# Cross attention: low halves on GpSimd, and a beginning in order of use

### What does this kernel compute?

```python
q = split(layernorm(x) @ Wq + bq)         # x: 128 x 512
k = split(ctx @ Wk + bk)                  # ctx: 2048 x 512
v = split(ctx @ Wv + bv)
logits = where(mask, q @ k.T / sqrt(32), -inf)
x = x + softmax(logits) @ v @ Wo + bo
```

### What was edited?

GpSimd computes all low halves of heads 0 to 11 and the even ones of heads 12 to 15, but for one; before, it computed four in all. At the start, each context block's splitting, keys and values stand together; the queries come sooner; the loads are issued in order of use, with the weights of the other groups after the shipments of the first group's keys. The output weight and the tables of the later stages are loaded after the last shipment of keys. The second half of the queries is shipped by SyncE instead of GpSimd, on semaphores of its own. TensorE's warming matmuls at the start are doubled.

```diff
 def low_by(a, k):
-    return "pool" if HURRY <= a < HURRY + 2 and k % 2 == 0 else "dve"
+    return "dve" if a >= H - HG and k % 2 or (a, k) == (H - 1, 2) else "pool"
 def cross_order():
     yield "weight", 0, 0
     yield "context", 0, 0
     yield "context", 0, 1
+    yield "weight", 2, 0
     yield "norm", 0, 0
+    yield from project("k", 0, 0)
     yield "context", 1, 0
     yield "context", 1, 1
-    yield from project("k", 0, 0)
+    yield from project("v", 0, 0)
     yield "latents", 0, 0
+    yield "masked", 0, 0
     yield "context", 2, 0
+    yield from project("k", 0, 1)
     yield "context", 2, 1
-    yield from project("k", 0, 1)
+    yield "queries", 0, 0
+    yield from project("v", 0, 1)
     yield "context", 3, 0
+    yield from project("k", 0, 2)
     yield "context", 3, 1
-    yield from project("k", 0, 2)
-    yield "weight", 2, 0
     yield from project("k", 0, 3)
-    yield "masked", 0, 0
-    yield "queries", 0, 0
-    yield "weight", 1, 0
-    yield from project("v", 0, 0)
-    yield "weight", 3, 0
-    yield from project("v", 0, 1)
     yield "score", 0, 0
     yield "score", 0, 1
     yield from project("v", 0, 2)
+    yield from project("v", 0, 3)
     yield "score", 0, 2
     yield "score", 0, 3
     yield "peak", 0, 0
-    yield from project("v", 0, 3)
+    yield "weight", 1, 0
+    yield "k_half", 1, 0
     yield "lanes", 0, 0
+    yield "k", 1, 0
     yield "score", 1, 0
     yield "score", 1, 1
-    yield "k_half", 1, 0
-    yield "k", 1, 0
+    yield from split("k", 1, 0)
     yield "score", 1, 2
     yield "score", 1, 3
-    yield from split("k", 1, 0)
     yield "peak", 1, 0
+    yield "weight", 3, 0
...
         @block.sync
             load_weight(0)
             load_context(0)
+            load_weight(2)
             sp.dma_start(x, x_dram).then_inc(x_in, 16)
-            load_context(1)
             sp.dma_start(bk_col[:], t["bk"]).then_inc(bias_in, 16)
             sp.dma_start(bq_col[:], t["bq"]).then_inc(bias_in, 16)
+            sp.dma_start(mask_words[MASK_LANE:MASK_LANE + 1, :], mask_dram).then_inc(mask_in, 16)
+            load_context(1)
+            sp.dma_start(wqo[:], t["wq"]).then_inc(wq_in, 16)
             load_context(2)
             load_context(3)
-            load_weight(2)
-            sp.dma_start(mask_words[MASK_LANE:MASK_LANE + 1, :], mask_dram).then_inc(mask_in, 16)
-            sp.dma_start(wqo[:], t["wq"]).then_inc(wq_in, 16)
-            load_weight(1)
-            load_weight(3)
-            sp.dma_start(bv_row[:], t["bv"].broadcast_to([P, D])).then_inc(row_in, 16)
-            sp.dma_start(bo_row[:], t["bo"].broadcast_to([P, D])).then_inc(row_in, 16)
             for kind, a, k in s.items:
                 if kind == "ship":
...
+                    if a == 0:
+                        load_weight((1, 3)[k])
+                        if k:
+                            sp.dma_start(bv_row[:], t["bv"].broadcast_to([P, D])).then_inc(row_in, 16)
+                            sp.dma_start(bo_row[:], t["bo"].broadcast_to([P, D])).then_inc(row_in, 16)
+                    if (a, k) == (G - 1, 1):
+                        sp.wait_ge(*s.full("queries", 1, 0))
+                        sp.dma_start(wqo[:], t["wo"]).then_inc(wo_in, 16)
+                        load_tables(sp)
                 elif kind == "queries":
                     if a == 1:
-                        sp.wait_ge(*s.full(kind, a, k))
-                        sp.dma_start(wqo[:], t["wo"]).then_inc(wo_in, 16)
-                        load_tables(sp)
+                        sp.wait_ge(q_lo, a + 1)
+                        ship_queries(nc.sync, a)
...
         @block.gpsimd
                 elif kind == "queries":
-                    pool.wait_ge(q_lo, a + 1)
...
                     if a == 0:
+                        pool.wait_ge(q_lo, a + 1)
+                        ship_queries(nc.gpsimd, a)
...
         @block.tensor
-            keep_clock(nc, psum["P"][BANKS["P"] - 1], identity[:], 13)
+            keep_clock(nc, psum["P"][BANKS["P"] - 1], identity[:], 26)
```

More of the change, by code:

```diff
@@ L478, in cross_attention @@
         wq_in, wo_in, norm_ready = sem("wq_in"), sem("wo_in"), sem("norm_ready")
-        q_hi, q_lo, q_in = sem("q_hi"), sem("q_lo"), [sem(f"q_in{i}") for i in range(HG)]
+        q_hi, q_lo, q_in = sem("q_hi"), sem("q_lo"), [[sem(f"q_in{a}_{i}") for i in range(HG)] for a in range(2)]
         k_in = [[sem(f"k_in{half}_{i}") for i in range(HG)] for half in range(2)]
@@ L506, in split_context, with ship_queries @@
             return ctxT[p][:, DC // 2 * half:DC // 2 * (half + 1), kc * BLOCK:(kc + 1) * BLOCK]
+        def ship_queries(queue, a):
+            for i in range(HG):
+                for lanes, p in enumerate((0, 0, 1)):
+                    queue.dma_start(q_lanes[lanes * DH:(lanes + 1) * DH, 8 * a + i:8 * a + 8:HG, :], q_parts[p][i * DH:(i + 1) * DH]).then_inc(q_in[a][i], 16)
         block = ctx.enter_context(nc.Block(no_gpsimd_drain=True))
@@ L616, in _ @@
                     out = bank(*item)
-                    pe.wait_ge(q_in[a % HG], SHIPPED * (a // 8 + 1))
+                    pe.wait_ge(q_in[a // 8][a % HG], SHIPPED)
                     pe.wait_ge(k_in[k // 2][a % HG], SHIPPED * (a // HG + 1))
@@ L751, in _ @@
                         for i in range(HG):
-                            act.wait_ge(q_in[i], SHIPPED)
+                            act.wait_ge(q_in[0][i], SHIPPED)
                     nc.scalar.copy(q_parts[0][:], q_full[:]).then_inc(q_hi, 1)
```

### What does the profiler show before the change?

How to read it: one execution, slowest core, us unless ns; L and a number is a source line. 1 busy time by engine, 2 the same in 40 slices (tenths; PEclk the granted TensorE clock), 3 DMA queues, 4 the chain that set the end, 5 groups by cost and what they waited for, 6 DMA issues and landing times.

```text
span 374.3 us, 7380 instructions; the slowest of 8 cores (365.3 to 374.3 us)
## 1 busy us (share of the span) xinstructions
PE 333.8 (89%) x2958; PEld 226.8 (61%) x2958; DVE 265.0 (71%) x446; ACT 200.5 (54%) x309; POOL 129.4 (35%) x79
## 2 busy tenths in 40 slices
PE   5679799999869999877789989999999997997993
PEld 5228746985659577755486744654555554554982
DVE  0676479979837999889513369556988999676753
ACT  2555047657626766569134424560778777574600
POOL 6034200005000002200017710880379999855001
PEclk9689899999969999969899999989999999999998
DMA  6999203419661034094099999977999999920000
GB/s 149 320 335 203 64 2 79 94 46 193 81 159 30 3 80 93 2 293 158 0 279 326 333 336 348 365 263 237 313 340 345 332 353 337 338 101 2 3 2 28
DMA packets 16644, 68.89 MB, mean 184 GB/s; under 512 B 3916, under 2 KB 4300, under 8 KB 10210
## 3 DMA queue, kind: packets, MB, share of 16 engines
q1 hardware_dynamic: 15698, 67.94, 59.1%
q0 software_dynamic: 912, 0.48, 0.6%
HBM read 61.37 MB, written 0.26 MB: 165 GB/s over the span
## 4 chain that ended last, share of the span: by engine, by line
PE 38%; DVE 7%; POOL 2%; issue 2%; ACT 1%; DVEq 0%
PE ma_psV L224 6%; PE sa_bank L224 4%; DVE halves L196 3%; PE ma_psY L53 2%; PE ma_quad L244 2%; PE ma_psY L55 2%; PE ma_psY L54 2%; PE ff_bank L224 2%; PE ma_psV L55 2%; PE ma_psV L54 2%; PE ma_psV L53 2%; PE ff_bank L53 1%; PE ff_bank L54 1%; PE ff_bank L55 1%; POOL halves L196 1%
## 5 line engine op out<-in xcount | busy, mean ns | idle before, releaser
L196 POOL TENSOR_TENSOR halves<-raw,halves 128x2048 bf16<-128x2048 f32 x13 | 63.4, 4892 | 32.8 <-ACT halves L184 32.8
L184 ACT CAST halves<-raw 128x2048 bf16<-128x2048 f32 x25 | 47.4, 1902 | 17.5 <-PE ma_psV L55 9.5
L737 ACT ACTIVATE xa_probs<-xa_psT 128x512 f32<-128x512 f32 x64 | 38.1, 599 | 33.9 <-PE xa_psT L636 33.2
L785 DVE TENSOR_REDUCE xa_row_max<-xa_psS 128x1 f32<-128x512 f32 x64 | 42.9, 685 | 11.5 <-PE xa_psS L624 10.8
L53 PE MATMUL xa_psP<-halves,context 128*128 128x128 bf16 x256 | 47.5, 227 | 0.0
L54 PE MATMUL xa_psP<-halves,context 128*128 128x128 bf16 x256 | 47.4, 227 | 0.0
L55 PE MATMUL xa_psP<-halves,context 128*128 128x128 bf16 x256 | 47.3, 227 | 0.0
L799 DVE TENSOR_TENSOR xa_pT<-xa_probs,xa_pT 128x512 bf16<-128x512 f32 x60 | 42.4, 709 | 0.2
L196 POOL TENSOR_TENSOR halves<-context,halves 128x2048 bf16<-128x2048 f32 x7 | 34.1, 4885 | 22.1 <-DVE ma_pT L1246 18.0
L739 ACT ACTIVATE xa_pT<-xa_psT 128x512 bf16<-128x512 f32 x60 | 35.7, 594 | 0.0
L624 PE MATMUL xa_psS<-xa_k_lanes,xa_q_lanes 97*128 97x512 bf16 x64 | 24.3, 389 | 11.6 <-DMA xa_k_lanes<-xa_k_hi 4.9
(11 more groups left out here) (238 smaller groups left out, 780.3 us busy)
## 6 DMA issues: line engine op xcount, KB each, us to landing
raw<-in_stream SPq DMA_DIRECT2D x32, 1024.0 KB, 14.2
context<-in_stream SPq DMA_DIRECT2D x16, 1024.0 KB, 14.0
xa_k_lanes<-xa_k_hi SPq DMA_DIRECT2D x64, 64.0 KB, 2.4
xa_k_lanes<-in_ctx SPq DMA_DIRECT2D x4, 512.0 KB, 10.0
xa_v_parts<-in_ctx SPq DMA_DIRECT2D x4, 512.0 KB, 13.2
xa_k_lanes<-xa_k_lo SPq DMA_DIRECT2D x32, 64.0 KB, 2.4
xa_wqo<-in_xattn_wq SPq DMA_DIRECT2D x1, 1024.0 KB, 15.4
xa_wqo<-in_xattn_wo SPq DMA_DIRECT2D x1, 1024.0 KB, 5.0
```

Of the source, the lines that this page charges most:

```text
L184: (self.nc.scalar.copy(hi, raw) if by == "act" else self.nc.gpsimd.tensor_scalar(hi, raw, 1.0, None, ALU.mult)).then_inc(self.high_done, 1)
L196: engine.tensor_tensor(lo, self.raw[i % self.slots], hi, ALU.subtract).then_inc(self.low_done[by], 1)
L737: ins = nc.scalar.activation(probs[:, k, :], src, ACT.Exp, scale=DH ** -0.5)
L785: nc.vector.tensor_reduce(row_max[:, a % 2, k:k + 1], src, AX.X, ALU.max).then_inc(s.sem_drained["S", "dve"], 1)
```

### How long did it take before?

| | |
|---|---|
| time, median of 3 runs | 373.16 us (371.28 to 374.25) |
| profiled execution, its time | 376.06 us |
| span of the slowest core (core 6), which the profile shows | 374.3 us |
| spans of the cores, 0 to 7 | 367.5, 367.8, 365.3, 367.1, 366.2, 369.2, 374.3, 372.0 us |
| TensorE, VectorE, ScalarE, GpSimd busy | 89%, 71%, 54%, 35% of the span |
| cross attention | about the first 175 us |

### What was predicted before the run?

Up to about 140 us TensorE was taken to set cross attention's pace, but for three hindrances: 373.2 us less 5 (keys), 2.5 (low halves) and 2 (start), about 364 us, range 357.5 to 371; chance 0.81 of over 1% faster.

### Faster or slower?

New time over old: 0.9949, so faster.

The changed kernel takes 371.75 us (median of 20 runs) against 373.88 us for the kernel before in the same runs: ratio 0.9949, 95% interval 0.9924 to 0.9973. It is faster by half a per cent, about 2 us, where about 9 us were forecast. The profiled execution took 370.76 us; its cores span 363.0, 365.1, 366.9, 363.9, 365.1, 368.7, 368.7 and 369.0 us, and the profile shows core 7.

What follows compares the result with a forecast made beforehand.

Steps and rivals of the forecast that it cites:

- the stall of the keys: 100 to 112 us, slowest core: TensorE waits 4.9 us for key lanes; late tables lower the time by some 5 us at most.
- the new order of the beginning: At the start, TensorE waits 2.6 us for query lanes, 8.0 us for context; gap-filling values and sooner queries win 2 us.
- The last heads: 140 to 165 us: VectorE busy 23.16 of 25 us; low halves moved to GpSimd win 2 to 3 us.
- the 1.33 us: GpSimd's expected time for each low half it takes over, 5.3 us for a head lasting about 8 us.
- The forecast danger: Matmul of the values: 55 late low halves cost about 0.25 us waiting each, taking all gains, to about 377 us.

### Why was the prediction wrong?

The main cause: the change wins about 3 us in the last six heads by moving the low halves to GpSimd, and no other part of it was seen to win time by itself; the stall of the keys, counted as 5 us, was worth nothing, and the new order of the beginning, which was to win 2 us more, wins none and costs part of those 3 us. With the order of the beginning put back and all else as changed, the kernel took 369.67 us, ratio 0.9884 (0.9843 to 0.9926) to the kernel before, against 0.9949 (0.9924 to 0.9973) for the whole change. These intervals just touch, so the cost of the beginning rests on the traces as well. With all else changed but the low halves left on VectorE, the ratio was 0.9982 (0.9955 to 1.0009).

**The stall of the keys, counted as 5 us: this step failed.** The prediction took a wait of 4.9 us for key lanes on the slowest core, and the slow clock behind it, and put them down as time won, since most other cores ended some 5 us earlier. With the output weight and the tables moved behind the last keys and nothing else changed, the stall was on no core of the profile, and the kernel took 372.6 us against 372.66 us, ratio 0.9999 (0.9974 to 1.0024). The prediction took the 5 us off the median of 373.2 us, but the stall was read in an execution of 376.06 us, 2.9 us above that median, on two cores of eight. There the stalls lengthened heads 1 to 9 by 1.8 us on the mean of the cores (75.9 against 74.1 us); over the other executions on record the mean span of a core is 367.2 us before and 367.4 us with the late tables, so what the profile caught is hardly what most executions pay. The time of eight cores is, besides, that of the last one, and the beginning scatters the cores by 3 to 8 us in the profiled executions, so that another core ends late: in the profile with the late tables the slowest took 370.8 us without a stall. How often the stall strikes no trace shows, as each kernel has one.

**The last heads, forecast 2 to 3 us: the mechanism was right.** VectorE sets the pace there, and without most of its low halves heads 10 to 15 took 33.5 us instead of 36.6 us on the mean of the cores, when the beginning was left as it was. In the changed kernel they took 34.9 us. TensorE's waits for row maxima in these heads (130 to 172 us), in the kernel before and in the one with only its beginning put back, are the same on all eight cores of each to 0.1 us:

```profile
PE xa_psS L624 <- DVE xa_row_max L785: 3.4, 3, 1.9
PE xa_psS L630 <- DVE xa_row_max L791: 1.0, 3, 0.5
```

That is 2.4 of the 3.1 us. TensorE's granted clock from 134 to 171 us rose too, from 0.90 to 0.95 on the cores before to 0.92 to 1.00, which the prediction did not count. GpSimd's low half took 1.167 us, not the 1.33 us of four of them before. The forecast danger, low halves that come too late for the values, cost TensorE in the changed kernel 1.2 to 2.1 us in all in two or three waits on GpSimd, in the last heads, and nothing in heads 1 to 9, which take 74.1 us with either engine.

**What the prediction did not see: three parts of the change are one.** GpSimd's low halves alone made the kernel slower, 376.09 us (ratio 1.0079), because GpSimd was also issuing the second half of the queries: 6.3 us in which it computed nothing, and for which TensorE waited 5.5 us for a low half. So the queries had to leave GpSimd. And with the queries on SyncE but the tables in head 3 as before, the keys stood behind both, and the kernel took 382.57 us (ratio 1.0249). The late tables bring nothing by themselves; they make the other two possible. The prediction priced each part as if it stood alone. The Trainium skill says of this, on the page "DMA: Bandwidth & Descriptors", section "Issuing engines are not separate DMA queues", that initiating DMAs on several engines at once saves only the time it takes to initiate the DMA, usually small beside the DMA itself. The trace agrees as to what is saved, but here it is not small: twelve issues of 0.53 to 0.54 us each came to 6.3 us, and head 3 took 16.1 us with them on GpSimd against 9.9 us without.

**The beginning, forecast 2 us: this step failed.** The queries do come sooner, and the first score is issued at 32.3 to 34.4 us instead of 38.0 to 40.4 us. But ScalarE's first exponential is no sooner: 55.7 us on the mean against 52.4 us, and in the other profiles 55.1 and 55.2 us with the new beginning against 52.8 to 55.0 us with the old one. The keys of the second group were put ahead of the scores of head 1, and the weights that they need now load behind twelve shipments and are split behind the row maxima. ScalarE and VectorE on the slowest core of the changed kernel, both weights, and the first exponential that waits for the second:

```profile
40.26 1.47 ACT L729 CAST halves<-xa_pT 128x1536 bf16<-128x1536 f32 x1
51.34 1.46 ACT L729 CAST halves<-xa_probs 128x1536 bf16<-128x1536 f32 x1
56.48 0.60 ACT L745 ACTIVATE xa_probs<-xa_psT 128x512 f32<-128x512 f32 x1 [3.67 <-DVE halves L784]
```

```profile
43.61 1.75 DVE L784 TENSOR_TENSOR halves<-xa_pT,halves 128x1536 bf16<-128x1536 f32 x1
54.61 1.75 DVE L784 TENSOR_TENSOR halves<-xa_probs,halves 128x1536 bf16<-128x1536 f32 x1
```

TensorE stands for 3.5 to 4.6 us on every core until the first of these subtractions ends, and then has the clock at its lower level for part of the next 15 us (0.74 between 40 and 60 us). The head that follows makes some of it up. With both weights loaded behind the context and split before the last values, the weight's wait was gone, head 1 began 2.4 us sooner than in the changed kernel, and the ratio was 0.9911 (0.9873 to 0.9949). That interval overlaps the changed kernel's, so the time alone does not show it; the mean span of a core, 363.4 against 366.3 us in another session, points the same way. Even so it was not shown to be faster than the old beginning (0.9884). The prediction read the lines that move the queries and the context, and did not follow the two `weight` items and their loads to the first instruction that needs them.

**What stays open.** The new beginning also costs about 1.4 us in heads 10 to 15 (34.9 against 33.5 us). On five of the eight cores TensorE waits there 1.0 to 1.3 us for key lanes, which it does on no core of the four kernels with the old beginning. On core 2, SyncE's queue and the wait:

```profile
136.20 0.59 SPq L543 DMA_DIRECT2D xa_k_lanes<-xa_k_lo  x1
136.83 1.22 SPq L543 DMA_DIRECT2D xa_k_lanes<-xa_k_hi  x2
138.09 1.64 SPq L543 DMA_DIRECT2D xa_k_lanes<-xa_k_lo  x1
139.78 1.22 SPq L543 DMA_DIRECT2D xa_k_lanes<-xa_k_hi  x2
```

```profile
140.56 0.38 PE L632 MATMUL xa_psS<-xa_k_lanes,xa_q_lanes 97*128 97x512 bf16 x1 [1.21 <-DMA xa_k_lanes<-xa_k_hi]
```

SyncE issues back to back, 24 shipments of about 0.63 us each, and one issue that takes 1.64 instead of 0.59 us is enough to be late. The traces of all kernels say where: the 24 issues begin 10.5 us before head 10 in each of them, and the longest of the last twelve is the 17th or 18th of the 24 on every core of the four kernels with the new beginning, and the 21st or 22nd on every core of the four with the old one. So the place goes with the beginning, and with neither the low halves nor the tables. Why one issue is long, and why the beginning shifts it, was not tried. On two cores there is, besides, a stop of 0.9 to 1.3 us in the last heads that no engine explains; with the weights early it is on five cores, 1.0 to 2.7 us, and in the six other kernels on none. The new order of items, the new order of loads other than the two weights, and the doubled warming matmuls were not tried apart, nor was the move of the queries to SyncE alone.

### What carries over to other kernels?

A stall seen on the slowest core of one profiled execution need not be in the median: see first how far that execution lies above the median, and how all cores scatter, before counting it. When work moves to an engine, list what that engine also issues: here twelve small DMA issues were a block of 6.3 us in which GpSimd computed nothing. And when loads are reordered "by use", follow each load through its splitting to the first instruction that needs it, the ones put last above all.

### What did the runs show that was not expected?

VectorE's subtraction for the row maximum, one element in each partition, took 0.163 us before and 0.298 us after, on the mean of 13 on core 0 between 60 and 170 us, for the same work. On core 0 of the changed kernel, GpSimd's and VectorE's timelines:

```profile
147.74 1.16 POOL L606 TENSOR_TENSOR xa_pT<-xa_probs,xa_pT 128x512 bf16<-128x512 f32 x1 [1.07 <-ACT xa_pT L747]
```

```profile
147.87 0.15 DVE L800 CAST xa_max_parts<-xa_neg_max 128x1 bf16<-128x1 f32 x1
148.05 0.86 DVE L801 TENSOR_TENSOR xa_max_parts<-xa_neg_max,xa_max_parts 128x1 bf16<-128x1 f32 x1
148.83 0.15 DVE L827 RECIPROCAL xa_inv_sum<-xa_psO 128x1 f32<-128x1 f32 x1
```

The subtraction has two inputs in SBUF; it starts inside GpSimd's low half and ends with it, at 148.91 against 148.90 us. The reductions of scores, which read PSUM, keep their 0.686 us. The Trainium skill, page "SBUF — State Buffer", section "Who interferes with whom", says that a VectorE instruction with two SBUF inputs contends with a GpSimd instruction that reads SBUF, and that the order of issue decides which of the two is blocked. The trace agrees with it, in these rows: GpSimd's began first, and VectorE's took 0.86 us. It cost little: heads 1 to 9 take 74.1 us with either engine on the low halves.
